# Order of TensorE's two kinds of score products within a block of attention pairs

**Profile.** The page is one execution under the profiler, slowest core; times in us unless marked ns, Lnnn a source line. Parts: engine busy times, 40 slices in busy tenths (PEclk is TensorE's granted clock), DMA queues, the critical chain, the costliest instruction groups (busy, mean ns, idle before and its releaser), DMA issues.

```text
span 230.4 us, 6426 instructions; the slowest of 8 cores (228.3 to 230.5 us)
## 1 busy us (share of the span) xinstructions
PE 217.7 (94%) x2656; PEld 121.5 (53%) x2656; DVE 182.7 (79%) x301; ACT 136.9 (59%) x247; POOL 176.0 (76%) x176
## 2 busy tenths in 40 slices
PE   7888999999999999999999989999998999999993
PEld 2322466555656566566555555556555557444430
DVE  3496799997999797978979998888898736587464
ACT  2665866758775677576646564956464457538430
POOL 1399889897979798889899987877778964375551
PEclk9997999999999999999999999999999999999999
DMA  6891000000000000000000000000000000000011
GB/s 133 254 305 63 3 3 1 6 0 3 3 0 3 3 3 0 3 1 3 3 0 3 3 1 3 0 3 3 1 3 3 0 3 3 0 0 4 1 46 46
DMA packets 4109, 5.28 MB, mean 23 GB/s; under 512 B 624, under 2 KB 2288, under 8 KB 4080
## 3 DMA queue, kind: packets, MB, share of 16 engines
q1 hardware_dynamic: 3520, 4.72, 7.0%
q10 hardware_dynamic: 560, 0.15, 0.3%
HBM read 4.35 MB, written 0.52 MB: 21 GB/s over the span
## 4 chain that ended last, share of the span: by engine, by line
PE 63%; DVE 23%; issue 6%; ACT 5%; POOL 1%; POOLq 0%; DVEq 0%; ACTq 0%
PE ps_s L861 14%; DVE mx L577 8%; PE ps_o L853 5%; PE ps_o L854 5%; PE ps_o L855 5%; PE ps_z L826 4%; PE ps_m L786 4%; PE ps_m L790 3%; PE ps_m L787 3%; PE ps_s L869 3%; DVE o_sb L588 3%; PE ps_o L939 3%; PE ps_m L891 3%; ACT p L429 3%; DVE q_lo L565 2%
## 5 line engine op out<-in xcount | busy, mean ns | idle before, releaser
L313 POOL TENSOR_TENSOR p_lo<-p 128x512 bf16<-128x512 f32 x126 | 133.3, 1081 | 26.7 <-ACT p L429 26.7
L429 ACT ACTIVATE p<-ps_s 128x512 f32<-128x512 f32 x128 | 69.7, 594 | 57.6 <-PE ps_s L861 30.4
L577 DVE TENSOR_REDUCE mx<-ps_z 128x2 bf16<-128x1024 f32 x61 | 74.5, 1221 | 8.3 <-PE ps_z L826 8.1
L853 PE MATMUL ps_o<-vt,p 128*128 128x65 bf16 x512 | 56.2, 193 | 0.6 <-DVE o_sb L588 0.4
L853 PEld LDWEIGHTS ps_o<-vt,p 128*128 128x128 bf16 x512 | 47.6, 97 | 16.3 <-issue 5.2
L854 PE MATMUL ps_o<-vt,p 128*128 128x64 bf16 x512 | 56.2, 195 | 0.0
L855 PE MATMUL ps_o<-vt,p_lo 128*128 128x65 bf16 x512 | 55.8, 192 | 0.0
L854 PEld LDWEIGHTS ps_o<-vt,p 128*128 128x128 bf16 x512 | 47.7, 97 | 5.6
L855 PEld LDWEIGHTS ps_o<-vt,p_lo 128*128 128x128 bf16 x512 | 47.8, 99 | 0.0
L861 PE MATMUL ps_s<-q_hi,kt 64*128 64x512 bf16 x128 | 25.2, 391 | 2.5 <-ACT p L429 1.7
L861 PE MATMUL ps_s<-q_lo,kt 64*128 64x512 bf16 x128 | 24.6, 380 | 0.0
(11 more groups left out here) (158 smaller groups left out, 374.5 us busy)
## 6 DMA issues: line engine op xcount, KB each, us to landing
w<-w SPq DMA_DIRECT2D x12, 256.0 KB, 8.5
x1T<-yT SPq DMA_DIRECT2D x1, 512.0 KB, 9.8
outT<-o_st SPq DMA_DIRECT2D x4, 128.0 KB, 1.9
y_tok<-y SPq DMA_DIRECT2D x1, 256.0 KB, 10.0
y_tok<-y SPq DMA_DIRECT2D x1, 128.0 KB, 2.7
y_tok<-y ACTq DMA_DIRECT2D x1, 128.0 KB, 3.3
w<-w SPq DMA_DIRECT2D x1, 128.0 KB, 8.3
b_col<-b_cols ACTq DMA_DIRECT2D x1, 12.5 KB, 4.5
```

The lines of the kernel that those rows point to most:

```text
L313: nc.gpsimd.tensor_tensor(p_lo[:, h, kc, :], p32[:, h, kc, :], p_hi(h, kc), ALU.subtract).then_inc(S["plo_ok"], 1)
L429: act.activation(p32[:, h, kc, :], ps_s[:, s % 2, :], ACT.Exp, scale=SCALE).then_inc(S["exp_ok"], 1)
L577: nc.vector.tensor_reduce(mx[:, x % 2, :, t], max_banks(x, t)[:, :, :], AX.X, ALU.max).then_inc(S["max_ok"], 1)
L853: mm(d, ph, vh, start=(kc == 0 and t == 0), stop=False, skip_group_check=True)
```

**Old kernel.**

- time, median of 3 runs: 232.39 us (231.91 to 232.68)
- the profiled execution's own time: 232.27 us
- its span (slowest core; all cores 228.3 to 230.5): 230.4 us
- TensorE matmuls busy: 217.7 us (94%)
- VectorE busy: 182.7 us (79%)
- ScalarE busy: 136.9 us (59%)
- GpSimd busy: 176.0 us (76%)
- TensorE granted clock: 1.00 from the second tenth of the span on
- chain that ended last: TensorE, VectorE, "issue", ScalarE: 63%, 23%, 6%, 5%

**Reference program.**

```python
q, k, v = (einsum(layernorm(x), W) + b).reshape(heads)      # 16 heads, d_k = 64
att = softmax(einsum('bhqd,bhkd->bhqk', q, k) / sqrt(64))
out = einsum('bhqk,bhkd->bhqd', att, v)
x = x + einsum('bne,de->bnd', out, Wo) + bo
x = x + ffn(layernorm(x))
```

**Patch.** In the loop over a pair's 24 steps, for every pair but the first (`x > 0`), `both_heads(x, s // 2)` is called behind the block with `queries_scores(n, t)` and its waits instead of ahead of it. For the first pair the order stays. No product is added or removed, and the other engines' lists are unchanged.

```diff
@@ -984,8 +984,8 @@
                 place = PE_AT | PE_FIRST if x == 0 else PE_AT
                 for at in range(1, 25):
                     s, step = (at - 1) // 3, (at - 1) % 3
-                    if step == 0 and s % 2 == 0:
-                        both_heads(x, s // 2)
+                    if x == 0 and step == 0 and s % 2 == 0:
+                        both_heads(0, s // 2)
                     if step == 0 and s % 2 == 0 and x + 1 < X:
                         n, t = x + 1, s // 2
                         if t == 0:
@@ -993,6 +993,8 @@
                             pe.wait_ge(S["qhi_ok"], n + 1)
                         pe.wait_ge(S["max_ok"], 3 if n == 1 and t == 0 else n * NB + t)
                         queries_scores(n, t)
+                    if x > 0 and step == 0 and s % 2 == 0:
+                        both_heads(x, s // 2)
                     if at == 1:
                         less_maxima(x)
                     if x == 0 and at in PE_FIRST_V:
```

**Predicted.** TensorE was taken to set the pace in the stage of the pairs, with only waits able to change; 6 times 0.35 us, 2.1 us, gave 234.5 us, between 232.6 and 236.6 us.

**Effect.** Slower: a run takes 1.2% more time than it did.

| | before | changed |
|---|---|---|
| first comparison, median | 232.16 us (4 runs) | 235.11 us (4 runs, 233.91 to 236.3) |
| ratio, 95% interval | | 1.0122 (1.0081 to 1.0164) |
| the same kernel once more, 4 runs | 232.22 us (9 runs) | 234.17 us, ratio 1.0083 (1.0069 to 1.0096) |
| from the subtraction of pair 0's maxima to that of pair 15, core at full clock | 166.41 us | 168.25 us |
| the profiled execution's own time | 232.27 us | 234.06 us |

The account below looks back on a forecast made before the run.

Parts of the forecast that it names:

- The price: Start of pair 6: both kinds of products done at 85.98 instead of 85.60, 0.38 us lost.
- two chains at the start of pair 6: Start of pair 6: exponential ending 84.50, products done 85.60; last maximum ending 84.87, products done 85.98.
- 6 times 0.35 us: Starts after pairs ending without an output projection (seven times, some losing less, some up to 0.8 us): 2.1 us in all.
- within a pair only the cycle is turned round and nothing changes: Within a pair: same products between one block's scores and the next's, so the wait for the exponentials keeps its distance.
- its rival: Maxima released 0.8 us earlier, VectorE runs ahead, last maximum comes in time: 232.3 us; chance within 0.3%: 0.16.
- the 0.8 of the forecast: In the strongest way to no loss, the maxima are released 0.8 us earlier.

**Why the prediction was right, and where it was off.**

The forecast was 2.1 us slower, 234.5 us; the change costs 1.9 us, 234.17 us when it was run again and 235.11 us the first time, where two of four executions had a core at a lower clock.

- **The cause is what was forecast: at the start of a pair the wait for that pair's last maximum now holds the scores of block 0 behind it.** Before, these scores, 0.66 us from their start to that of the next products, ran while VectorE finished the maximum. With the swap made in block 0 alone the kernel lost 2.9 us between the first and the last pair. With the last maximum halved in length, the changed order took only 0.3 us longer than the old one instead of 1.84, and at the starts that the forecast had worked out, those of pairs 6 and 8, the two were equal. TensorE's wait for the maxima stands in the changed kernel's trace with 4.0 us, against 0.2. Undoing the swap in block 0 alone gave back only 0.65 us of the 1.84, as blocks 1 to 3 alone cost 1.2 us: the pair start is the main cause, but the two halves are not separate costs.
- **The price was right for the start from which it was worked out.** The forecast compared two chains at the start of pair 6, one through the exponential and one through the maximum, and found 0.38 us between them. Measured: 10.69 us from pair 5 to 6 against 10.31, and 10.69 against 10.32 from pair 7 to 8. It also said that asking for the maxima earlier wouldn't make the last one come earlier there, since VectorE is busy; it began 8.34 us after the subtraction of pair 5 instead of 8.43.
- **"6 times 0.35 us" has nearly the right sum and the wrong parts.** The seven pairs that end without an output projection took +0.30, +0.64, +0.38, +0.37, +0.07, -0.16 and +0.90 us, together 2.5. Only five starts had the wait, those of pairs 2, 4, 6, 8 and 14. The largest loss is that at pair 14: there TensorE stood for 1.24 us, and the subtraction came 2.34 us after the start of the last maximum (173.41) instead of 1.70 us (171.05), 0.64 us, all but the whole length of the scores. At pair 4, with a wait of 1.12 us, it was 0.64 us as well. TensorE's rows, before and changed:

```profile
171.43 0.39 PE L861 MATMUL ps_s<-q_hi,kt 64*128 64x512 bf16 x2
...
172.41 0.40 PE L826 MATMUL ps_z<-kt,q_hi 64*128 64x512 bf16 x2 [0.16 <-DVE mx L577]
172.75 0.62 PE L869 MATMUL ps_s<-neg,mx 128*128 128x128 bf16 x8
```

```profile
169.01 0.40 PE L826 MATMUL ps_z<-kt,q_hi 64*128 64x512 bf16 x2 [0.23 <-DVE mx L577]
...
174.77 0.40 PE L826 MATMUL ps_z<-kt,q_hi 64*128 64x512 bf16 x2 [1.24 <-DVE mx L577]
175.00 0.39 PE L861 MATMUL ps_s<-q_hi,kt 64*128 64x512 bf16 x2
...
175.75 0.62 PE L869 MATMUL ps_s<-neg,mx 128*128 128x128 bf16 x8
```

- **The step that failed is that within a pair only the cycle is turned round and nothing changes.** It holds where VectorE keeps up. Where its list is full it doesn't: in pair 13, which has the gates of the routing in it, the scores of block 2 stood behind a wait of 0.23 us for the maximum before (the row at 169.01). The next maximum began no later for it, 6.09 us after the pair's subtraction against 6.10; but the last one began 0.26 us later, as two VectorE instructions of the gates (L545, L549) took 1.35 us together instead of 1.09. Pair 2, with the statistics of a layer norm in VectorE's list, takes 0.33 us longer. That comes from blocks 1 to 3: with the swap in block 0 alone the pair takes 11.95 us as before, and with the swap everywhere but in block 0 12.28 us as in the changed kernel. In its trace a VectorE instruction of 4 columns (L503) takes 0.98 us instead of 0.68. Both lengths hang on where GpSimd's work stands at that moment (last section); that these lengths make up the two pairs' losses is read from the traces and wasn't tested by itself.
- **Time also came back, which the forecast had only as its rival.** Asking for the maxima earlier in blocks 1 to 3 (0.66 us, and not the 0.8 of the forecast) does let VectorE run ahead in places: with block 0 alone swapped the loss was 2.9 us, with blocks 1 to 3 swapped as well 1.84. In pair 5 little came of it: the maxima behind block 1, 2 and 3 began 0.36, 0.00 and 0.09 us earlier. The pair from 14 to 15 became 0.4 us shorter and that from 10 to 11 0.7 us, where a VectorE instruction happened to take 0.68 us instead of 1.30 (last section). As a way to no loss it fell short by 1.9 us.

So the total was right partly by luck. The five starts with a wait cost 2.3 us by these spacings (0.30, 0.64, 0.38, 0.37 and 0.64), near the 2.1 of the forecast. Losses elsewhere, 0.85 us together, and time given back, 1.35 us, were not in its sum, and only because these two nearly cancel did the total come near the forecast. What stays open: why the two halves of the change don't add up, and why from pair 4 to 5 and 11 to 12 the order of blocks 1 to 3 moves 0.1 to 0.5 us this way or that.

**What to carry to other kernels.**

Two calls that each wait for something can have the same distance to their sources in either order, and the order still matters. Here it paid to put the one whose wait ends last behind the other, whose work then runs under the wait. Look for the place where the regular pattern breaks (here the pair's start, where all four maxima are wanted at once), price it there, and ask of each in-order list what else stands behind the wait. A test that shortens the suspected wait in both orders told more here than one that moved work out of its way and put the wait somewhere else; but read its result pair by pair, since a small difference in the total can be a sum of larger ones of both signs.

**What the runs showed of the hardware.**

**A VectorE instruction with both inputs in SBUF takes longer while a GpSimd subtraction runs.** On core 2 of the changed kernel (ns: minimum, median, maximum), instructions of VectorE with one input in PSUM and then some with both in SBUF:

```profile
L598 DVE TENSOR_TENSOR oT_lo<-ps_m,oT_hi x16: 676/682/693, 36.0 to 199.4; 128x512 bf16<-128x512 f32 x16
...
L641 DVE TENSOR_TENSOR rw_lo<-rw,rw_hi x1: 1133/1133/1133, 58.4 to 58.4; 128x16 bf16<-128x16 f32 x1
...
L560 DVE TENSOR_TENSOR k_lo<-kt x14: 678/1364/1498, 28.9 to 174.5; 128x512 bf16<-128x512 f32 x14
```

With one input from PSUM 16 instructions keep to 676 to 693 ns. With both from SBUF 512 columns take from 678 to 1498 ns, and 16 columns 1133. GpSimd, whose list is nearly all subtractions from SBUF, is busy for 76% of the span. Its two instructions beside the L560 that began at 84.53 us and took 1.38:

```profile
84.33 1.04 POOL L313 TENSOR_TENSOR p_lo<-p 128x512 bf16<-128x512 f32 x1
85.32 1.48 POOL L313 TENSOR_TENSOR p_lo<-p 128x512 bf16<-128x512 f32 x1
```

VectorE's instruction ends 0.54 us behind the end of the GpSimd instruction that ran when it started, and the next one of GpSimd takes 1.48 us instead of 1.04. So it is with all of L560 in this trace: 12 of the 14 end 0.54 to 0.55 us behind the end of the GpSimd instruction that ran at their start, and the two that took 0.68 us started less than 0.1 us ahead of that end. GpSimd's spans are rough in the profile, but the two engines' records fit each other here. The Trainium skill, SBUF — State Buffer, section "Who interferes with whom", has it that a VectorE instruction with two SBUF inputs contends with a GpSimd instruction that reads SBUF; these rows agree. As VectorE shows no idle time ahead of any L560, the waiting is in the instruction's recorded time. L503, a TENSOR_SCALAR of 4 columns from SBUF to SBUF, shows the same: it took 0.68 us before and 0.98 in the changed kernel in pair 2, and ended 0.02 to 0.03 us behind a GpSimd subtraction each time. The median of L560 was 1058 ns before and 1364 ns in the changed order, 0.3 us more in most pairs, but mostly where VectorE then had to wait anyway. In the pair from 10 to 11 it went the other way and counted: 1.30 us before, where GpSimd's running instruction ended 0.76 us after the start, and then 0.68, where it ended after 0.07. These are VectorE's rows there, before and changed:

```profile
126.12 1.30 DVE L560 TENSOR_TENSOR k_lo<-kt 128x512 bf16<-128x512 f32 x1
...
130.26 0.58 DVE L554 SCALAR_TENSOR_TENSOR kt<-ps_m,b_col,kt 128x384 f32<-128x384 f32 x1
```

```profile
128.77 0.68 DVE L560 TENSOR_TENSOR k_lo<-kt 128x512 bf16<-128x512 f32 x1
...
132.30 0.58 DVE L554 SCALAR_TENSOR_TENSOR kt<-ps_m,b_col,kt 128x384 f32<-128x384 f32 x1
```

From the one to the other 4.14 us before and 3.53 now, with gaps of at most 0.04 us on VectorE. In this pair the two kernels with 1.30 us took 12.60 and 12.43 us, the changed kernel and the one with block 0 put back, both with 0.68, took 11.91 and 12.00 us. That is read from four traces and was not tested alone.

**The clock fell for some microseconds on some cores, in either order.** The stretch from 20 to 30 us, core 1 of before and then core 4 of the changed kernel (busy time of each engine; PEclk is the third figure from the end):

```profile
20.00:30.00 10.00, 9.94 (x97) 4.47 (x96) 6.96 (x8) 7.12 (x14) 8.74 (x9) 0.85 0.01 3
```

```profile
20.00:30.00 10.00, 9.55 (x97) 4.61 (x96) 6.93 (x8) 7.21 (x14) 8.72 (x9) 0.88 0.01 3
```

On these cores the 512-column products go from 0.38 to 0.63 us for about 3 us, which is the level of 1.2 GHz (granted clock 0.50 from 20 to 23 us on core 1 of before), after waits of 0.64 and 0.95 us in pair 0 that the cores at full clock had as well. It costs 1.6 us between pair 0 and pair 1 (11.6 against 10.0 us), as much before as after. Since some core nearly always has it, it sets the slowest core's time in both kernels and drops out of the comparison. A core can have it twice: with the values' lower half moved, core 5 had it from 10.8 and from 21.0 us (mean clock 0.985) and took 236.5 us, against 234.2 for core 0, which had it once. The executions of about 236.2 us in the first comparison may be of this kind; their traces weren't kept.
